# Attention scores of a gated cross-attention block: three split products become one float32 product, and the mask row is converted batch by batch

## The chip, the cores and the metric

The kernel runs on one core of one Trainium2 chip. The metric is the device time of one execution in microseconds (us). The kernel before takes 729.08 us (median of 3 runs, 728.45 to 731.57).

## The reference

A Flamingo-style block on x of shape (64, 128, 128) with a context of (64, 77, 96): gated cross-attention, then a gated top-2 mixture of 8 experts. Everything is float32. The part that the change touches is the score matrix of each batch with its mask.

```
q = (layernorm(x) @ Wq)   -> 16 heads of 8      k, v = (context @ Wk), (context @ Wv)
scores = einsum('bhid,bhjd->bhij', q, k) * 8 ** -0.5            # per batch: 16 x 128 x 77
scores = where(context_mask[:, None, None, :], scores, -finfo.max)
attn   = softmax(scores);  out = (attn @ v).reshape(...) @ Wo
x = x + tanh(g_xattn) * out
x = x + tanh(g_ffn) * ffn(layernorm(x))        # top 2 of 8 experts, gate * sigmoid(gate) * value
```

## The kernel before

The program has two long stages and a short last one. The first (`attend`, lines 616 to 1017) does attention, the second layernorm and the routing for the 64 batches; the second (`experts`, lines 385 to 507) runs 135 tiles of 128 tokens through their experts; the last adds the two expert results of each token. The change touches `attend` alone.

`attend` is a software pipeline written out by hand. In step s each engine works on several batches at once: scores of batch s, values, keys and query of batch s + 2 (`vkq`), softmax numerators and the product with the values of batch s - 1, output projection of batch s - 2, layernorm of batches s + 4 and s - 3, routing of batches s - 5 to s - 8. `s.has(lag)` says whether batch s + lag exists. Steps -4 to 11 and 56 to 71 are unrolled; steps 12 to 55 are a hardware loop whose body holds four steps. Every engine runs its own list of instructions strictly in the order of the code; `need(engine, s, signal, step)` is a wait on a semaphore that another engine (or the same one) counts up once a batch. Inside the loop the values waited for come from registers, so the sequencer of the engine spends a few register instructions on them.

How the scores are made before (lines 777 to 796 on TensorE, 999 to 1012 on VectorE):

- The 16 heads are 4 groups of 4 heads. Group g has the 32 rows 32g to 32g + 31 of q and k (4 heads of 8), and its own PSUM bank `ps_s[:, g]` of 4 x 77 = 308 columns. The key operand `kbd` is block-shaped: four copies of k, each multiplied by a 0/1 column `khead`, so one product with 32 contracted rows gives the 4 heads side by side.
- The mask term: once at the start ScalarE converts the whole mask from uint8 to bfloat16 (L693, 128 x 4928, 0 or -3.39e38). For each batch four bfloat16 matmuls (L788) multiply a 128 x 128 matrix `first_b`, whose first row is ones and the rest zero, with the mask row, and so write the mask into the four banks (`start=True`).
- The scores themselves are split so that fast `float32r` products keep float32 accuracy: VectorE masks off the low bits of k and q (L1008, `kq_high`), subtracts (L1011, `kq_low`), and spreads the high part of k (L329, `kbd` part 0); GpSimd spreads the low part (L329, `kbd` part 1); ScalarE copies the high part of q (L737, `q_high`). TensorE then adds high x high, high x low and low x high: 3 rounds of 4 matmuls, one for each group, round by round (L793).
- A float32 matmul of this program (L802 to L805, L816, L850 and others) is written as one instruction in the code and stands in the profile as two weight loads and two matmuls; a `float32r` one (L793) and a bfloat16 one (L788) stand as one of each. The transposes (L816, L824, L827, L836, L839) also stand as one.

In a step TensorE's list is: mask (L788), scores (L793), `vkq` (L802 to L805), transposes of `prob` (L816, L824), of `onorm` (L827) and of the two layernorm results (L836, L839), the product with the values (L850, L855), output projection (L867), router (L869) and ranks (L874). The transposes L816 write the bank that `onorm` (VectorE, L957) reads, so they wait for `onorm_done`; L912, the first VectorE instruction of a step, waits for `wo_done`, which the last L874 signals. VectorE's list goes on with L920, L927, L932, L940, L943, L946, L957 (`onorm`), statistics and routing, then the row maximum (L988), the subtraction (L996, `sub_done`), and the split L1008, L1011, L329 of batch s + 2. The mask matmul of step s waits for `sub_done` of step s - 1 and for the operands of the split.

Of the kernel before, what the change touches and what calls it, by code (L numbers as in the profile page):

```python
# [5 lines left out]
P = 128  # L6
ALU = mybir.AluOpType
ACT = mybir.ActivationFunctionType
F32 = mybir.dt.float32
F32R = mybir.dt.float32r  # L10
BF16 = mybir.dt.bfloat16
# [8 lines left out]
GROUPS = 4  # L20
# [4 lines left out]
GATE_EPS = 1e-8  # L25
HIGH = 0xFFFFF000
MASKED = 3.3895313892515355e38


def flamingo_block(nc, x, ctx_in, mask, g_xattn, g_ffn, wq, wk, wv, wo, wg, w11, w12, w2, out):  # L30
# [20 lines left out]
    with ExitStack() as es:  # L51
# [61 lines left out]

        mask_u8 = sb("mask_u8", [P, NB * M], U8)
        mask_b = sb("mask_b", [P, NB, M], BF16)
        ones_b = sb("ones_b", [P, P], BF16)
        first_b = sb("first_b", [P, P], BF16)
        band = sb("band", [P, HEADS])
# [6 lines left out]
        vkq = sb("vkq", [P, 2, 2 * D + M + P])  # L125
        kq_high = sb("kq_high", [P, 2, M + P])
        kq_low = sb("kq_low", [P, 2, M + P], F32R)
        q_high = sb("q_high", [P, 2, P], F32R)
        kbd = sb("kbd", [P, 2, 2, HPG, M], F32R)
        vbd = sb("vbd", [P, UNROLL, 2, HEADS, VW])  # L130
# [32 lines left out]
        const_pool = sem("const_pool")  # L163
        mask_done = sem("mask_done")
        s_wo = sem("s_wo")
# [63 lines left out]
        xn2_done = sem("xn2_done")  # L229
        high_done = sem("high_done")  # L230
        low_done = sem("low_done")
        qh_done = sem("qh_done")
        kh_done = sem("kh_done")
        kl_done = sem("kl_done")
        vbd_done = sem("vbd_done")
# [34 lines left out]
        def run(eng, plan, step, before_loop=lambda: None, turn=lambda j, looped: None):  # L270
# [27 lines left out]
            m8_kept: (-6,), pick_done: (-6,), row8_done: (-7,), prow_done: (-7,), next_done: (-7,), dest_done: (-8,),  # L298
            tok_done: (-8,), high_done: (2,), qh_done: (1,), low_done: (2,), kh_done: (2,), kl_done: (1,), vbd_done: (1,),

# [22 lines left out]
        XN = len(XC) - 1  # L323
        EARLY, VALUES, ROUTING = 5, 6, 10

        def spread_keys(eng, s, lag, part):

            k = s.par(lag)
            return eng.tensor_tensor(out=kbd[:, k, part, :, :], in0=(kq_high, kq_low)[part][:, k, 0:M].unsqueeze(1).to_broadcast([P, HPG, M]),  # L329
                                     in1=khead[:, :].unsqueeze(2).to_broadcast([P, HPG, M]), op=ALU.mult)  # L330

        with ExitStack() as ps_es:
# [212 lines left out]
            def _(pool):  # L545
# [14 lines left out]
                def constants_of_values():  # L560
                    pool.memset(vhead[:, :, :], 1.0).then_inc(const_pool, 1)
                    pool.memset(vbd[:, :, :, :, :], 1.0).then_inc(const_pool, 1)
                    pool.memset(ones_b[:, :], 1.0)
                    pool.memset(first_b[:, :], 0.0).then_inc(const_pool, 1)
                    pool.wait_ge(const_pool, 3)
                    pool.memset(first_b[0:1, :], 1.0).then_inc(const_pool, 1)

                    v = vhead[:, 0, :].rearrange("p (a b) -> p a b", b=2)
                    pool.affine_select(out=v[:, :, 0], in_=v[:, :, 0], compare_op=ALU.is_ge, fill=0.0,
                                       base=KA - 1, pattern=[[0, HEADS // 2]], channel_multiplier=-1)  # L570
                    pool.affine_select(out=v[:, :, 1], in_=v[:, :, 1], compare_op=ALU.is_ge, fill=0.0,
                                       base=-KA, pattern=[[0, HEADS // 2]], channel_multiplier=1)

                    w = vhead[:, 1, :].rearrange("p (a b) -> p a b", b=HPC)
                    pool.affine_select(out=w, in_=w, compare_op=ALU.is_ge, fill=0.0,
                                       base=0, pattern=[[0, NC_B], [-KB, HPC]], channel_multiplier=1).then_inc(const_pool, 1)
                    pool.wait_ge(const_pool, 5)
# [38 lines left out]
                def step(s):  # L616
# [3 lines left out]
                    if s.at(1):  # L620
                        constants_of_routing()
                    if s.has(1):

                        need(pool, s, sc_done, -1)
                        need(pool, s, low_done, -1)
                        spread_keys(pool, s, 1, 1).then_inc(kl_done, 1)
                    if s.has(1):
# [47 lines left out]
            def _(act):  # L675
# [6 lines left out]
                for b in range(FIRST + 6):  # L682
                    load_ctx(Step(attend, 0, b, False), 0)
                act.dma_start(mask_u8[:, :], mask.rearrange("b m -> (b m)").unsqueeze(0).to_broadcast([P, NB * M])).then_inc(s_mask, 16)
                act.dma_start(gains[:, 0:1], g_xattn.unsqueeze(0).to_broadcast([P, 1])).then_inc(s_g, 16)
                act.dma_start(gains[:, 1:2], g_ffn.unsqueeze(0).to_broadcast([P, 1])).then_inc(s_g, 16)

                def step(s):
                    if s.at(-2):

                        act.wait_ge(s_mask, 16)
                        act.wait_ge(const_dve, 2)
                        act.activation(mask_b[:, :, :].rearrange("p b m -> p (b m)"), mask_u8[:, :], ACT.Identity,  # L693
                                       bias=unmasked[:, 0:1], scale=MASKED).then_inc(mask_done, 1)
                    if s.at(-1):
# [20 lines left out]
                    if s.has(2):  # L716
                        need(act, s, vkq_done)

                        need(act, s, vbd_done, -1)
                        need(act, s, low_done, -2)  # L720
                        act.activation(vkq[:, s.par(2), :], ps_t[:, 0:2 * D + M + P], ACT.Copy).then_inc(vkq_copied, 1)  # L721
# [11 lines left out]
                    if s.has(1):  # L733

                        need(act, s, sc_done, -1)
                        need(act, s, high_done, -1)
                        act.activation(q_high[:, s.par(1), :], kq_high[:, s.par(1), M:], ACT.Copy).then_inc(qh_done, 1)  # L737
                    if s.has(-5):
# [24 lines left out]
            def _(pe):  # L763
# [3 lines left out]
                def step(s):  # L767
# [3 lines left out]
                    if s.at(0):  # L771
                        pe.wait_ge(mask_done, 1)
                        pe.wait_ge(const_pool, VALUES)
                        pe.wait_ge(s_wo, 2 * 16)
                    if s.at(6):
                        pe.wait_ge(const_pool, ROUTING)
                    if s.has(0):

                        k = s.par(0)
                        need(pe, s, low_done, -2)  # L780
                        need(pe, s, kh_done, -2)
                        need(pe, s, kl_done, -1)
                        need(pe, s, qh_done, -1)
                        need(pe, s, sub_done, -1)
                        bias = mask_b[:, bass.ds(s.n(0), 1), :] if s.looped else mask_b[:, s.n(0):s.n(1), :]

                        for g in range(GROUPS):
                            pe.matmul(ps_s[:, g, 0:SW], first_b[:, :], bias.to_broadcast([P, HPG, M]), start=True, stop=False)  # L788

                        for q_part, k_part in ((0, 0), (0, 1), (1, 0)):  # L790
                            for g in range(GROUPS):
                                rows_g = slice(g * GR, (g + 1) * GR)
                                last = pe.matmul(ps_s[:, g, 0:SW], (q_high[rows_g, k, :], kq_low[rows_g, k, M:])[q_part],  # L793
                                                 kbd[rows_g, k, k_part, :, :].rearrange("p h m -> p (h m)"),
                                                 start=False, stop=(q_part == 1))
                        last.then_inc(sc_done, 1)
# [84 lines left out]
            def _(dve):  # L881
# [12 lines left out]
                def step(s):  # L894
# [104 lines left out]
                    if s.has(2):  # L999


                        need(dve, s, sc_done)
                        need(dve, s, kl_done, -1)
                        need(dve, s, qh_done, -1)
                        need(dve, s, vkq_copied)
                        k = s.par(2)
                        both = vkq[:, k, 2 * D:2 * D + M + P]
                        dve.tensor_scalar(out=kq_high[:, k, :].bitcast(U32), in0=both.bitcast(U32), scalar1=HIGH, scalar2=None,  # L1008
                                          op0=ALU.bitwise_and).then_inc(high_done, 1)
                        need(dve, s, high_done)  # L1010
                        dve.tensor_tensor(out=kq_low[:, k, :], in0=both, in1=kq_high[:, k, :], op=ALU.subtract).then_inc(low_done, 1)  # L1011
                        spread_keys(dve, s, 2, 0).then_inc(kh_done, 1)

# [139 lines left out]
```

## Time and profile before

| | us |
|---|---|
| median of 3 runs | 729.08 |
| the profiled execution, its own time | 729.22 |
| span in its trace | 727.4 |
| TensorE (PE) busy | 629.6 (87%) |
| TensorE weight loads (PEld) busy | 584.7 (80%) |
| VectorE (DVE) busy | 572.1 (79%) |
| GpSimd (POOL) busy | 507.0 (70%) |
| ScalarE (ACT) busy | 427.2 (59%) |

The span is that of one profiled execution; 1.8 us of its own time lie around it. Busy times overlap, and a matmul's duration holds its latency, so that starts of successive matmuls say more than durations. `attend` takes the first 430 us or so, the experts the stretch to about 695 us, the last sum the rest. Batch periods are read as the distance between the first L788 of successive steps.

### The profile page before, as it was taken

Reading aid. Unit: us, or ns where it says so; the run is one execution under the profiler, and the core shown is the slowest. Engines: PE = TensorE matmul, PEld = TensorE weight load, DVE = VectorE, ACT = ScalarE, POOL = GpSimd, SP = SyncE. Lnnn points to the kernel's source line nnn. Section 1 sums busy time; section 2 is a strip of 40 time slices with the busy share of each in tenths; the row PEclk is TensorE's granted clock in tenths of the full one; section 3 lists DMA queues with packets and bytes.
Section 4 is the critical chain, followed back from the end, with each engine's and each line's share of the span. In section 5 each row is a group of like instructions: output and inputs, shape, how many; then the busy total and the mean of one; then the engine's idle time right before and its main releaser. Section 6 shows DMA issues by size and latency. Waiting matters only on the chain. (4 is left out here: it accounts for less than half of the span.)

```text
span 727.4 us, 21653 instructions
## 1 busy us (share of the span) xinstructions
PE 629.6 (87%) x5915; PEld 584.7 (80%) x5916; DVE 572.1 (79%) x1889; ACT 427.2 (59%) x1052; POOL 507.0 (70%) x973
## 2 busy tenths in 40 slices
PE   3899999999999999999999982099999999999400
PEld 2799999999999999999999882099999999998300
DVE  3788999999999999999999953556787778665477
ACT  5467777777777777777777752134444444443174
POOL 5533777877777777777787766548888888878600
PEclk9999999999999999999999985589999999999755
DMA  8900111111111111111111000223333333322199
GB/s 231 290 19 18 36 38 35 38 39 39 35 37 36 33 39 39 38 35 35 33 39 35 24 20 28 67 67 88 92 86 89 85 88 90 88 81 78 33 352 341
DMA packets 60552, 54.77 MB, mean 75 GB/s; under 512 B 9261, under 2 KB 51058, under 8 KB 60512
## 3 DMA queue, kind: packets, MB, share of 16 engines
q1 hardware_dynamic: 44224, 30.18, 14.6%
q0 software_dynamic: 8416, 17.06, 7.0%
q10 hardware_dynamic: 7872, 7.06, 3.4%
q8 instruction: 18, 0.29, 0.2%
q14 instruction: 22, 0.18, 0.1%
HBM read 32.01 MB, written 22.71 MB: 75 GB/s over the span
## 5 line engine op out<-in xcount | busy, mean ns | idle before, releaser
L665 POOL DMA_INDIRECT expert_in<-pay,dest x128 | 130.5, 1020 | 52.9 <-issue 51.8
L410 POOL DMA_INDIRECT expert_out<-ye,to x135 | 136.4, 1010 | 31.0 <-POOL to L406 18.5
L447 PE MATMUL ps_s<-xeT,w1e 128*128 128x128 f32 x1080 | 145.8, 278 | 0.3
L447 PEld LDWEIGHTS ps_s<-xeT,w1e 128*128 128x128 f32 x1080 | 132.9, 194 | 2.5 <-issue 1.9
L850 PE MATMUL ps_ao<-vbd,probT 128*128 128x54 f32 x1024 | 123.9, 275 | 0.0
L850 PEld LDWEIGHTS ps_ao<-vbd,probT 128*128 128x128 f32 x1024 | 121.0, 194 | 1.1
L426 ACT ACTIVATE sg<-ps_s 128x256 f32<-128x256 f32 x135 | 51.7, 383 | 89.1 <-PE ps_s L447 87.8
L491 DVE TENSOR_TENSOR ff<-sg,ps_s 128x256 f32<-128x256 f32 x135 | 56.8, 421 | 56.5 <-ACT sg L426 37.1
L996 DVE TENSOR_TENSOR prob<-ps_s,smax 128x1024 f32<-128x1024 f32 (+1 forms) x128 | 96.4, 794 | 2.2
L721 ACT ACTIVATE vkq<-ps_t 128x461 f32<-128x461 f32 x64 | 35.6, 557 | 102.7 <-PE ps_t L805 96.0
L988 DVE TENSOR_REDUCE smax<-ps_s 128x16 f32<-128x1232 f32 x64 | 91.5, 1429 | 2.3 <-PE ps_s L793 2.3
L715 ACT ACTIVATE prob<-prob 128x1232 f32<-128x1232 f32 x64 | 77.9, 1217 | 0.2 <-DVE prob L996 0.2
L505 DVE TENSOR_SCALAR w1e<-w_s 128x512 f32 x135 | 72.6, 539 | 5.2 <-PE ps_s L447 2.4
L639 POOL TENSOR_TENSOR rstd<-vare,neg_half 128x2 f32<-128x2 f32 x71 | 50.7, 713 | 27.5 <-DVE vare L974 27.5
L329 POOL TENSOR_TENSOR kbd<-kq_low,khead 128x308 fp32r<-128x308 f32 x64 | 46.5, 727 | 25.6 <-DVE kq_low L1011 24.4
L788 PE MATMUL ps_s<-mask_b,first_b 128*128 (+1 forms) x256 | 45.7, 301 | 1.6 <-DVE kbd L329 0.9
L406 POOL TENSOR_TENSOR to<-xe,no_row 128x1 uint32<-128x1 uint32 x135 | 34.4, 255 | 16.5 <-DVE ye L498 13.8
L912 DVE SCALAR_TENSOR_TENSOR x_all<-ps_bw,gains,x_all 128x128 f32 (+1 forms) x64 | 22.5, 351 | 27.1 <-PE ps_bw L874 23.5
L458 PE MATMUL ps_ao<-w_s,ff 128*128 x272 | 42.3, 278 | 1.1 <-DVE ye L498 1.0
L724 ACT ACTIVATE probT<-ps_ao 128x512 f32<-128x512 f32 x64 | 37.9, 593 | 5.6 <-PE ps_ao L816 5.6
L816 PE MATMUL ps_ao<-ident,prob 128*128 128x128 f32 x256 | 39.0, 275 | 2.2 <-DVE onorm L957 2.2
L458 PE MATMUL ps_bw<-w_s,ff 128*128 x268 | 40.9, 275 | 0.0
(152 smaller groups left out, 1602.6 us busy)
## 6 DMA issues: line engine op xcount, KB each, us to landing
xe<-expert_in SPq DMA_DIRECT2D x135, 66.0 KB
yk<-expert_out SPq DMA_DIRECT2D x32, 256.0 KB, 6.1
ctxT<-in_ctx ACTq DMA_DIRECT2D x64, 96.0 KB, 1.9
out<-x_all SPq DMA_DIRECT2D x16, 256.0 KB, 6.1
expert_out<-ye,to POOLq DMA_INDIRECT x135
w_s<-in_L_ffn_W SPq DMA_DIRECT2D x2, 1024.0 KB, 10.7
expert_in<-pay,dest POOLq DMA_INDIRECT x128, 2.4
w_s<-in_L_ffn_W SPq DMA_DIRECT2D x8, 128.0 KB, 5.7
```

What stands on the lines that cost most here:

```text
L410: pool.indirect_dma_start(out=expert_out[:, :], out_offset=bass.IndirectOffsetOnAxis(ap=to[:, s.slot(-3), :], axis=0), in_=ye[:, s.slot(-3 ...
L426: act.activation(sg[:, s.par(0), :], ps_h[:, s.slot(0), 0:I], ACT.Silu).then_inc(silu_done, 1)
L447: last = pe.matmul(ps_h[:, s.slot(0), c * P:(c + 1) * P], w1e[:, s.slot(0), c * P:(c + 1) * P], xeT[:, s.slot(0), :], start=True, stop=True)
L458: last = pe.matmul(ps_y[s.par(0)][:, 0:D], ff[:, s.slot(-2), c * P:(c + 1) * P], w2_s[:, bass.ds(e, 1), c, :].rearrange("p a n -> p (a n)" ...
L491: dve.tensor_tensor(out=ff[:, s.slot(0), :], in0=sg[:, s.par(0), :], in1=ps_h[:, s.slot(0), I:2 * I], op=ALU.mult).then_inc(f_done, 1)
L505: dve.tensor_scalar(out=w1e[:, s.slot(2), :], in0=w1_s[:, bass.ds(e, 1), :].rearrange("p a n -> p (a n)"), scalar1=1.0, scalar2=None, op0= ...
L639: pool.tensor_tensor(out=rstd[:, k, :], in0=vare[:, k, :], in1=neg_half[:, :], op=ALU.pow).then_inc(rstd_done, 1)
L665: pool.indirect_dma_start(out=expert_in[:, :], out_offset=bass.IndirectOffsetOnAxis(ap=dest[:, s.slot(-8), c:c + 1], axis=0), in_=pay[:, s ...
L715: act.activation(prob[:, s.par(-1), :], prob[:, s.par(-1), :], ACT.Exp).then_inc(exp_done, 1)
L850: pe.matmul(ps_o[:, :, 2 * c * VW:2 * (c + 1) * VW], probT[:, c * P:(c + 1) * P], vb[:, 0, 2 * c:2 * c + 2, :].rearrange("p h d -> p (h d) ...
L988: dve.tensor_reduce(out=smax[:, s.par(0), :].rearrange("p (g h) -> p g h", g=GROUPS), in_=sc, axis=AX_X, op=ALU.max).then_inc(max_done, 1)
L996: last = dve.tensor_tensor(out=part, in0=sc[:, :, :, lo:hi], in1=top.to_broadcast([P, GROUPS, HPG, hi - lo]), op=ALU.subtract)
```

## The change

Each batch's scores are one float32 product for each head group: 4 matmuls (8 in the profile's way of counting, each with a weight load) take the place of 12, with `vkq` itself as the query operand and a `kbd` of float32 with one part. L1008, L1011, the ScalarE copy L737 and the GpSimd L329 go, and with them `kq_high`, `kq_low`, `q_high`; VectorE keeps one spreading of the keys, now straight from `vkq`. The order of the four products is group by group, as before within a round.

The mask is no longer converted as a whole. In each step, in the place of L737, ScalarE converts the 77 entries of one batch into a ring `mrow` of four rows; the mask matmul of group g takes one contracted row, partition 32g of `mrow` and of a matrix of ones. `first_b` and two memsets of it go. Waits: TensorE waits for `kbd_done`, `sub_done` and `mrow_done`; ScalarE's `vkq` copy waits for `kbd_done` instead of `low_done`.

```
-        mask_b = sb("mask_b", [P, NB, M], BF16)
+        mrow = sb("mrow", [P, UNROLL, M], BF16)
-        first_b = sb("first_b", [P, P], BF16)
-        kq_high = sb("kq_high", [P, 2, M + P])
-        kq_low = sb("kq_low", [P, 2, M + P], F32R)
-        q_high = sb("q_high", [P, 2, P], F32R)
-        kbd = sb("kbd", [P, 2, 2, HPG, M], F32R)
+        kbd = sb("kbd", [P, 2, HPG, M])
...
@@ gpsimd
-                    pool.memset(first_b[:, :], 0.0).then_inc(const_pool, 1)
-                    pool.wait_ge(const_pool, 3)
-                    pool.memset(first_b[0:1, :], 1.0).then_inc(const_pool, 1)
...
-                        need(pool, s, sc_done, -1)
-                        need(pool, s, low_done, -1)
-                        spread_keys(pool, s, 1, 1).then_inc(kl_done, 1)
...
@@ scalar
                     if s.at(-2):
-
                         act.wait_ge(s_mask, 16)
                         act.wait_ge(const_dve, 2)
-                        act.activation(mask_b[:, :, :].rearrange("p b m -> p (b m)"), mask_u8[:, :], ACT.Identity,
-                                       bias=unmasked[:, 0:1], scale=MASKED).then_inc(mask_done, 1)
...
-                        need(act, s, low_done, -2)
+                        need(act, s, kbd_done, -2)
                         act.activation(vkq[:, s.par(2), :], ps_t[:, 0:2 * D + M + P], ACT.Copy).then_inc(vkq_copied, 1)
...
-                        need(act, s, sc_done, -1)
-                        need(act, s, high_done, -1)
-                        act.activation(q_high[:, s.par(1), :], kq_high[:, s.par(1), M:], ACT.Copy).then_inc(qh_done, 1)
+                        need(act, s, sc_done, -3)
+
+                        row = mask_u8[:, bass.ds(s.n(1), 1), :] if s.looped else mask_u8[:, s.n(1):s.n(2), :]
+                        act.activation(mrow[:, s.slot(1), :], row.rearrange("p a m -> p (a m)"), ACT.Identity,
+                                       bias=unmasked[:, 0:1], scale=MASKED).then_inc(mrow_done, 1)
...
@@ tensor
-                        need(pe, s, low_done, -2)
-                        need(pe, s, kh_done, -2)
-                        need(pe, s, kl_done, -1)
-                        need(pe, s, qh_done, -1)
+                        need(pe, s, kbd_done, -2)
                         need(pe, s, sub_done, -1)
-                        bias = mask_b[:, bass.ds(s.n(0), 1), :] if s.looped else mask_b[:, s.n(0):s.n(1), :]
+                        need(pe, s, mrow_done, -1)
 
                         for g in range(GROUPS):
-                            pe.matmul(ps_s[:, g, 0:SW], first_b[:, :], bias.to_broadcast([P, HPG, M]), start=True, stop=False)
-
-                        for q_part, k_part in ((0, 0), (0, 1), (1, 0)):
-                            for g in range(GROUPS):
-                                rows_g = slice(g * GR, (g + 1) * GR)
-                                last = pe.matmul(ps_s[:, g, 0:SW], (q_high[rows_g, k, :], kq_low[rows_g, k, M:])[q_part],
-                                                 kbd[rows_g, k, k_part, :, :].rearrange("p h m -> p (h m)"),
-                                                 start=False, stop=(q_part == 1))
+                            r = g * GR
+                            pe.matmul(ps_s[:, g, 0:SW], ones_b[r:r + 1, :],
+                                      mrow[r:r + 1, s.slot(0), :].unsqueeze(1).to_broadcast([1, HPG, M]), start=True, stop=False)
+
+                        for g in range(GROUPS):
+                            rows_g = slice(g * GR, (g + 1) * GR)
+                            last = pe.matmul(ps_s[:, g, 0:SW], vkq[rows_g, k, 2 * D + M:2 * D + M + P],
+                                             kbd[rows_g, k, :, :].rearrange("p h m -> p (h m)"), start=False, stop=True)
                         last.then_inc(sc_done, 1)
...
@@ vector
-                        need(dve, s, kl_done, -1)
-                        need(dve, s, qh_done, -1)
                         need(dve, s, vkq_copied)
                         k = s.par(2)
-                        both = vkq[:, k, 2 * D:2 * D + M + P]
-                        dve.tensor_scalar(out=kq_high[:, k, :].bitcast(U32), in0=both.bitcast(U32), scalar1=HIGH, scalar2=None,
-                                          op0=ALU.bitwise_and).then_inc(high_done, 1)
-                        need(dve, s, high_done)
-                        dve.tensor_tensor(out=kq_low[:, k, :], in0=both, in1=kq_high[:, k, :], op=ALU.subtract).then_inc(low_done, 1)
-                        spread_keys(dve, s, 2, 0).then_inc(kh_done, 1)
+                        dve.tensor_tensor(out=kbd[:, k, :, :], in0=vkq[:, k, 2 * D:2 * D + M].unsqueeze(1).to_broadcast([P, HPG, M]),
+                                          in1=khead[:, :].unsqueeze(2).to_broadcast([P, HPG, M]), op=ALU.mult).then_inc(kbd_done, 1)
```

The order of the instructions changes at two places that matter. On TensorE, one step from the last matmul of the step before to the first transpose; before (each row is one instruction of the code, so a float32 one is one row):

```order
L867 MATMUL ps_bw<-wo_s,probT 128x128 [waits xt_copied,wo_taken,pb_copied,pc_copied]
L788 MATMUL ps_s<-mask_b,first_b 128x308 [waits qh_done,kl_done,sub_done,kh_done,low_done]
L788 MATMUL ps_s<-mask_b,first_b 128x308 x3
L793 MATMUL ps_s<-kbd,q_high 128x308 x8
L793 MATMUL ps_s<-kbd,kq_low 128x308 x4
L802 MATMUL ps_t<-wv_s,ctxT 128x128 [waits s_ctx1,xt_copied]
L803 MATMUL ps_t<-wv_s,ctxT 128x128
L804 MATMUL ps_t<-ctxT,wk_s 128x77
L805 MATMUL ps_t<-xt,wq_s 128x128
L816 MATMUL ps_ao<-ident,prob 128x128 [waits onorm_done,exp_done]
```

and with the change:

```order
L839 MATMUL ps_bw<-wo_s,probT 128x128 [waits xt_copied,wo_taken,pb_copied,pc_copied]
L761 MATMUL ps_s<-mrow,ones_b 128x308 [waits mrow_done,sub_done,kbd_done]
L761 MATMUL ps_s<-mrow,ones_b 128x308 x3
L766 MATMUL ps_s<-kbd,vkq 128x308 x4
L774 MATMUL ps_t<-wv_s,ctxT 128x128 [waits s_ctx1,xt_copied]
L775 MATMUL ps_t<-wv_s,ctxT 128x128
L776 MATMUL ps_t<-ctxT,wk_s 128x77
L777 MATMUL ps_t<-xt,wq_s 128x128
L788 MATMUL ps_ao<-ident,prob 128x128 [waits onorm_done,exp_done]
```

Twelve score matmuls have become four, nothing else on TensorE has moved. On ScalarE, at the start of the program (steps -3 to -1), before:

```order
L711 ACTIVATE xn<-x_all,shift,rstd 128x128 [waits shift_done]
L732 ACTIVATE xt<-ps_t 128x256 [waits xt_done]
L679 DMA ctxT<-in_ctx 96x256
L693 ACTIVATE mask_b<-mask_u,unmasked 128x4928 [waits const_dve,s_mask]
L711 ACTIVATE xn<-x_all,shift,rstd 128x128 [waits shift_done]
L721 ACTIVATE vkq<-ps_t 128x461 [waits vkq_done]
```

and with the change:

```order
L685 ACTIVATE xn<-x_all,shift,rstd 128x128 [waits shift_done]
L706 ACTIVATE xt<-ps_t 128x256 [waits xt_done]
L656 DMA ctxT<-in_ctx 96x256
L685 ACTIVATE xn<-x_all,shift,rstd 128x128 [waits shift_done,const_dve,s_mask]
L695 ACTIVATE vkq<-ps_t 128x461 [waits vkq_done]
```

The long conversion is gone, and the layernorm activation that stood behind it keeps the wait for the mask's transfer.

## Rows read from the trace of the kernel before

**Rows 1.** The page, part 1: busy time and share of the span.
```profile
PE 629.6 (87%) x5915; PEld 584.7 (80%) x5916; DVE 572.1 (79%) x1889; ACT 427.2 (59%) x1052; POOL 507.0 (70%) x973
```

**Rows 2.** Windows: start:end, length; busy of PE, PEld, DVE, ACT, POOL; clock; DMA share.
```profile
36.00:409.00 373.00, 373.00 (x3775) 341.51 (x3774) 342.41 (x1204) 278.19 (x640) 275.86 (x552) 1.00 0.11 34
```

**Rows 3.** Timeline of PE, one step of the loop: start, duration, engine, line, operation.
```profile
307.39 0.19 PE L874 MATMUL ps_bw<-pick,ones_b 128*128 128x8 bf16 x2
307.44 0.69 PE L788 MATMUL ps_s<-mask_b,first_b 128*128 x4
308.06 0.56 PE L793 MATMUL ps_s<-kbd,q_high 32*128 32x308 f32 x8
308.44 0.32 PE L793 MATMUL ps_s<-kbd,kq_low 32*128 32x308 f32 x4
308.70 0.49 PE L802 MATMUL ps_t<-wv_s,ctxT 96*128 96x128 f32 x2
309.02 0.39 PE L803 MATMUL ps_t<-wv_s,ctxT 96*128 96x128 f32 x2
309.69 0.27 PE L816 MATMUL ps_ao<-ident,prob 128*128 128x128 f32 x1
```

**Rows 4.** Timeline of PE cut at 308.25 us: the first round of scores alone.
```profile
308.06 0.42 PE L793 MATMUL ps_s<-kbd,q_high 32*128 32x308 f32 x4
```

**Rows 5.** Three lines from 300 to 400 us: durations min/median/max in ns.
```profile
L793 PE MATMUL ps_s<-kbd,kq_low x64: 294/298/304, 302.0 to 397.9; 32*128 32x308 f32 x64
...
L802 PE MATMUL ps_t<-wv_s,ctxT x32: 275/326/378, 302.2 to 398.4; 96*128 96x128 f32 x32
...
L804 PE MATMUL ps_t<-ctxT,wk_s x32: 232/254/275, 302.8 to 398.8; 96*128 96x77 f32 x32
```

**Rows 6.** Timeline of PE: first mask matmuls of step 2 and of step 61.
```profile
33.22 0.56 PE L788 MATMUL ps_s<-mask_b,first_b 128*128 128x308 bf16 x3
...
409.63 0.56 PE L788 MATMUL ps_s<-mask_b,first_b 128*128 128x308 bf16 x3
```

**Rows 7.** Timeline of DVE around the end of one step and the start of the next.
```profile
312.73 0.26 DVE L1008 TENSOR_SCALAR kq_high<-vkq 128x205 uint32<-128x205 uint32 x1
313.02 0.37 DVE L1011 TENSOR_TENSOR kq_low<-vkq,kq_high 128x205 fp32r<-128x205 f32 x1
...
314.10 0.35 DVE L912 SCALAR_TENSOR_TENSOR x_all<-ps_bw,gains,x_all 128x128 f32 x1 [0.32 <-PE ps_bw L874]
```

**Rows 8.** Timelines: onorm on DVE, first transpose's weight load, first and third step.
```profile
302.73 0.29 DVE L957 TENSOR_TENSOR onorm<-ps_ao,rden 128x128 f32<-128x128 f32 x1 [0.22 <-DVE m L946]
...
303.10 0.14 PEld L816 LDWEIGHTS ps_ao<-ident,prob 128*128 128x128 f32 x1
...
315.31 0.29 DVE L957 TENSOR_TENSOR onorm<-ps_ao,rden 128x128 f32<-128x128 f32 x1
...
315.96 0.14 PEld L816 LDWEIGHTS ps_ao<-ident,prob 128*128 128x128 f32 x1
```

**Rows 9.** Timelines of ACT and POOL in the loop: what the split costs them.
```profile
311.93 0.34 ACT L737 ACTIVATE q_high<-kq_high 128x128 fp32r<-128x128 f32 x1
...
308.43 0.72 POOL L329 TENSOR_TENSOR kbd<-kq_low,khead 128x308 fp32r<-128x308 f32 x1
```

**Rows 10.** Timelines of ACT and POOL at the start of the program.
```profile
8.39 4.40 ACT L693 ACTIVATE mask_b<-mask_u,unmasked 128x4928 bf16<-128x4928 uint8 x1 [1.19 <-DMA mask_u<-in_mask_BxS_bf]
12.70 0.48 ACT L711 ACTIVATE xn<-x_all,shift,rstd 128x128 f32<-128x128 f32 x1
...
9.40 0.20 POOL L642 TENSOR_TENSOR shift<-neg_mean,rstd 128x2 f32<-128x2 f32 x1
```

**Rows 11.** Timeline of PE: the first scores of the program.
```profile
18.57 1.19 PE L788 MATMUL ps_s<-mask_b,first_b 128*128 128x308 bf16 x4 [0.76 <-ACT q_high L737]
...
20.76 0.80 PE L802 MATMUL ps_t<-wv_s,ctxT 96*128 96x128 f32 x2
```

**Rows 12.** Timeline of PE: the transposes after the last but one scores.
```profile
417.64 0.30 PE L816 MATMUL ps_ao<-ident,prob 128*128 128x128 f32 x1 [0.33 <-DVE onorm L957]
```

More of the change, by code:

```diff
@@ L9 @@
 F32 = mybir.dt.float32
-F32R = mybir.dt.float32r
 BF16 = mybir.dt.bfloat16
@@ L25 @@
 GATE_EPS = 1e-8
-HIGH = 0xFFFFF000
 MASKED = 3.3895313892515355e38
@@ L111, in flamingo_block @@
         yk = sb("yk", [P, YR, TOPK, CB, D])
-        mask_u8 = sb("mask_u8", [P, NB * M], U8)
-        mask_b = sb("mask_b", [P, NB, M], BF16)
+        mask_u8 = sb("mask_u8", [P, NB, M], U8)
+        mrow = sb("mrow", [P, UNROLL, M], BF16)
         ones_b = sb("ones_b", [P, P], BF16)
-        first_b = sb("first_b", [P, P], BF16)
         band = sb("band", [P, HEADS])
@@ L163, in flamingo_block @@
         const_pool = sem("const_pool")
-        mask_done = sem("mask_done")
+        mrow_done = sem("mrow_done")
         s_wo = sem("s_wo")
@@ L229, in flamingo_block @@
         xn2_done = sem("xn2_done")
[L230 to L234, printed above, removed]
+        kbd_done = sem("kbd_done")
         vbd_done = sem("vbd_done")
@@ L298, in flamingo_block @@
             m8_kept: (-6,), pick_done: (-6,), row8_done: (-7,), prow_done: (-7,), next_done: (-7,), dest_done: (-8,),
-            tok_done: (-8,), high_done: (2,), qh_done: (1,), low_done: (2,), kh_done: (2,), kl_done: (1,), vbd_done: (1,),
+            tok_done: (-8,), mrow_done: (1,), kbd_done: (2,), vbd_done: (1,),
             xe_done: (2,), xe_copied: (2,), h_done: (0,), silu_done: (0,), f_done: (0,), w1_copied: (2,),
@@ L323, in flamingo_block @@
         XN = len(XC) - 1
[L324 to L330, printed above, removed]
+        EARLY, VALUES, ROUTING = 5, 4, 8
         with ExitStack() as ps_es:
@@ L563, in constants_of_values @@
                     pool.memset(ones_b[:, :], 1.0)
-                    pool.memset(first_b[:, :], 0.0).then_inc(const_pool, 1)
-                    pool.wait_ge(const_pool, 3)
-                    pool.memset(first_b[0:1, :], 1.0).then_inc(const_pool, 1)
+                    pool.wait_ge(const_pool, 2)
                     v = vhead[:, 0, :].rearrange("p (a b) -> p a b", b=2)
@@ L576, in constants_of_values @@
                                        base=0, pattern=[[0, NC_B], [-KB, HPC]], channel_multiplier=1).then_inc(const_pool, 1)
-                    pool.wait_ge(const_pool, 5)
+                    pool.wait_ge(const_pool, 3)
                     pool.affine_select(out=w, in_=w, compare_op=ALU.is_ge, fill=0.0,
@@ L621, in step @@
                         constants_of_routing()
-                    if s.has(1):
-                        need(pool, s, sc_done, -1)
-                        need(pool, s, low_done, -1)
-                        spread_keys(pool, s, 1, 1).then_inc(kl_done, 1)
                     if s.has(1):
@@ L683, in _ @@
                     load_ctx(Step(attend, 0, b, False), 0)
-                act.dma_start(mask_u8[:, :], mask.rearrange("b m -> (b m)").unsqueeze(0).to_broadcast([P, NB * M])).then_inc(s_mask, 16)
+                act.dma_start(mask_u8[:, :, :].rearrange("p b m -> p (b m)"), mask.rearrange("b m -> (b m)").unsqueeze(0).to_broadcast([P, NB * M])).then_inc(s_mask, 16)
                 act.dma_start(gains[:, 0:1], g_xattn.unsqueeze(0).to_broadcast([P, 1])).then_inc(s_g, 16)
@@ L771, in step @@
                     if s.at(0):
-                        pe.wait_ge(mask_done, 1)
                         pe.wait_ge(const_pool, VALUES)
```

## The prediction

> **What bounds the kernel now.** I read the busy times first [rows 1]: TensorE leads with 87%, VectorE follows with 79%. An average over stages says little, so next the windows: from 36 to 409 us, nearly the whole of the attention stage, TensorE is busy for 373.00 of 373.00 us at a granted clock of 1.00, VectorE for 342 [rows 2]. In that stretch the period of a batch is 6.38 us: the first mask matmul of step 2 starts at 33.22 and that of step 61 at 409.63, 59 periods in 376.4 us [rows 6]. The timeline of one step shows TensorE's matmuls starting one behind the other without a wait [rows 3], while VectorE stands idle for 0.32 us until TensorE's last rank matmul lets it start its next step [rows 7]. So in steps 2 to 61 TensorE's own list sets the pace, 60 times, and the change has to be costed by the time that its list takes, not by what the other engines save. Outside that stretch the start of the program (before 33 us) is a chain across engines, and the change touches that too.
>
> **The stretch that changes on TensorE.** Four mask matmuls start at 307.44, the first two rounds of scores at 308.06, the third at 308.44, the `vkq` matmuls at 308.70 [rows 3]: 1.26 us. What it is made of:
> - A matmul of 128 x 128 rows blocks the array: the mask's four start 0.13 us apart (group of 0.69 us, one of them 0.30, so 0.39 from first to last), 0.52 for the four.
> - Matmuls of different head groups run side by side. The first round of four is a group of only 0.42 us [rows 4], and the eight of the first two rounds plus their weights take 0.38 until the third begins. A round is 0.13 us (308 columns as long as one mask matmul), the first weight load 0.11 beside it.
> - Where the size of the tile in the array changes, from 128 rows to 32 and back, there is a gap: 0.62 less 0.52, so 0.10 ahead of the scores; 0.26 less 0.13, so 0.13 behind them.
>
> Now the new list. **Mask:** one contracted row in each 32-row tile, so the four can run side by side like a round: 0.13. The gap of 0.10 stands ahead of them instead of behind, with some 0.03 of weight load. Together 0.26 in the place of 0.62. The float32 weights (0.11) load under the mask round. **Scores:** the first step is how long one pass of a float32 product takes. The shortest record of such a pass is 275 ns with 128 columns and 232 with 77 [rows 5]: 43 ns for 51 columns, 0.84 ns each. The `float32r` pass has 294 ns with 308 columns [rows 5]; taking off the 168 ns that do not depend on columns (275 less 128 x 0.84) leaves 126, or 0.41 a column. A float32 pass thus streams at half the rate, 0.26 us for 308 columns, and a product has two passes.
>
> The second step decides the sign: how eight passes of 0.26 fall on four head groups. The code gives each product as one instruction, and the rows show that both passes of a product stand together before the next product's (L802 x2, then L803 x2) [rows 3]. Group 0's second pass cannot start before its first has streamed. Matmuls start in the order of the list in every row that I have, and if that holds here, group 1's first pass starts only together with group 0's second, group 1's second with group 2's first, and so on: a staircase of five stages, 5 x 0.26 = 1.30 us, instead of two. Before, the rounds were written in the order that hides this. No row before tests whether a matmul may pass a waiting one of another group, so both ends have to stand: 0.52 if it may, 1.30 if not, 2.08 if float32 passes of different groups do not overlap at all. I take 1.30.
>
> The Trainium skill, "TensorE: Matmul & The Clock Gate", section "The mechanism", says that weight loads may be pulled ahead but that matmuls start and end strictly in program order; by that rule the sum is the one with 1.30. The same page's section "Measured speedup vs the span model" gives four row tiles a speedup of 3.07; an estimate by it would be 8 x 0.26 / 3.07 = 0.68 us for the scores, and a faster kernel, the first rival below.
>
> Sum for a warm step: 0.10 + 0.03 + 0.13 + 1.30 + 0.10 = 1.66 us against 1.26, so +0.40, times 60 steps = **+24.0 us**. (With 0.13 for the last gap and no weight load exposed it is the same.)
>
> **The start.** ScalarE converts the whole mask in 4.40 us, and the layernorm activation behind it begins at 12.70 [rows 10]. With the conversion gone it can begin at 8.39 by its own list, but it needs the shift of GpSimd, done at 9.60 [rows 10]. That is 3.1 us earlier, and everything behind follows: **-3.1**. The next limit there, transfers of x and context, is the reason to take not more. The first two steps' scores run at nearly half speed: mask to `vkq` takes 2.19 us [rows 11] against 1.26. At twice the warm times the new stretch takes about 0.05 + 0.26 + 5 x 0.52 + 0.2 = 3.1, and there ScalarE and VectorE wait for it: 2 x 0.9 = **+1.8**.
>
> **The end of the stage.** The last two steps have no `vkq` work, and the transposes wait 0.33 us for `onorm` [rows 12]; the gap between scores and transposes is large enough for the longer scores: 0.
>
> **The others.** VectorE saves L1008 and L1011, about 0.58 us a step from the first's start to the start of the spreading [rows 7]; GpSimd saves 0.72 and ScalarE exchanges 0.34 for an activation of 77 elements, which I take as the same [rows 9]. None of them sets the pace [rows 2, 7], so 0 us each; VectorE will idle 0.32 + 0.58 + 0.40 a step instead of 0.32. The new waits replace five by three, on results that are older than a step's slack: `mrow` of the next batch is made in the place of `q_high`, which never held TensorE in the loop. If that cover were gone, its price would be the 0.34 [rows 9] a step.
>
> Sum against the profiled execution: 729.2 + 24.0 - 3.1 + 1.8 = 751.9, and the median of the runs (729.08) lies 0.14 below that execution, so **752 us**.
>
> **Rivals.**
> - *Two rounds.* A free head group need not wait for a busy one, or the first passes of all groups go first. The scores then take 0.52, the stretch 0.88, so TensorE's list is 0.38 shorter. Not all of it comes out, since the transposes then meet `onorm`: its end lies only 0.08 us ahead of the transposes' weight load in the first step of the loop body and 0.36 in the third [rows 8], and that chain begins at the rank matmuls, which do not move. Of 0.38 the loop's first step keeps 0, the second perhaps 0.15, the other two 0.3: 44 steps give 8. The 16 unrolled ones give up to 6.1, the cold two 1.3, the start 3.1: 729.2 - 18.5 = 711. For it: the rounds of [rows 4] are side by side. Against: those rounds were written in that order. This is the case on the other side; its point of decision is whether a group's first pass starts before group 0's second.
> - *One after another.* Float32 passes of different groups do not overlap. Eight stages: another 3 x 0.26 x 60 = 47 us and 3 at the start: 802. Against it: `float32r` reads operands of the same width side by side.
> - *Mask not side by side.* One-row tiles run in turn: +0.39 x 60 = 23, so 775.
> - *A mixture near zero.* The staircase overlaps by more than a stage, or the gaps vanish, and the gain at the start cancels it: 727 to 731.
>
> **Chances.** Staircase 0.66, two rounds 0.20, one after another 0.07, mask in turn 0.04, near zero 0.03. A measurement can tell about 0.5% (3.6 us) from no change. Faster 0.20, same 0.03, slower 0.77. The staircase's own range is 744 to 757 (the pass at 0.25 to 0.27, the start's gain between 0 and 4.4, the cold steps between 0 and 2); the range for 8 in 10 has to reach to the two rounds: **708 to 758**.
>
> **What would show it.** In the changed kernel's timeline the eight score passes should take 1.3 us from the first start to the `vkq` weights, with starts in five steps 0.26 apart, two at each of the middle ones; the mask round should be one group of about 0.3; mask to `vkq` 1.5 to 1.6; the period near 6.78; VectorE's wait at the step's start near 1.3 us; ScalarE's second layernorm activation at about 9.6. Passes that start all four together, or a wait of the transposes for `onorm` in the loop, would make it the first rival; starts 0.26 apart eight times the second.

## The result and the profile after

The changed kernel takes 707.44 us (median of 4 runs, 707.29 to 708.33), the kernel before 729.44 on the same chip: ratio 0.969, 95% interval 0.965 to 0.973. The forecast was 752 us and slower; the measured time lies just below the range, near the first rival (711). The profiled execution took 707.55 us with a span of 705.8, so 21.6 us less than the span of 727.4 before.

Part 1 of the page of the changed kernel, then its windows (columns as in [rows 2]):

```profile
PE 606.9 (86%) x5659; PEld 561.8 (80%) x5660; DVE 523.5 (74%) x1761; ACT 431.0 (61%) x1051; POOL 464.1 (66%) x907
```

```profile
100.00:350.00 250.00, 248.33 (x2475) 224.60 (x2467) 209.76 (x777) 199.81 (x445) 176.37 (x367) 1.00 0.12 38
```

TensorE is no longer busy for the whole window, as it was in [rows 2]: something else has begun to hold it. The timeline of PE over one step of the loop:

```profile
302.79 0.19 PE L846 MATMUL ps_bw<-pick,ones_b 128*128 128x8 bf16 x2
302.91 0.32 PE L761 MATMUL ps_s<-mrow,ones_b 1*128 1x308 bf16 x4
303.06 0.69 PE L766 MATMUL ps_s<-kbd,vkq 32*128 32x308 f32 x8
303.68 0.49 PE L774 MATMUL ps_t<-wv_s,ctxT 96*128 96x128 f32 x2
```

The same view with the window cut at 303.2, and then begun at 303.5, which sets the two rounds of the scores apart:

```profile
303.06 0.43 PE L766 MATMUL ps_s<-kbd,vkq 32*128 32x308 f32 x4
```

```profile
303.32 0.43 PE L766 MATMUL ps_s<-kbd,vkq 32*128 32x308 f32 x4
```

Eight passes, and they start four and four, 0.26 us apart. They are the two passes of each group's product side by side with those of the other groups; no staircase. From the mask to `vkq` it is 0.77 us, with 0.10 of gap ahead of the mask (the last rank matmul starts at 302.81, the mask at 302.91), against 1.26 with next to no gap [rows 3]. TensorE's list is thus some 0.4 us shorter. The four one-row mask matmuls are one group of 0.32, where the 128-row ones were 0.69.

The first mask matmuls of steps 2, 12, 56 and 61 in the timeline of PE:

```profile
27.88 0.31 PE L761 MATMUL ps_s<-mrow,ones_b 1*128 1x308 bf16 x4
...
86.76 0.31 PE L761 MATMUL ps_s<-mrow,ones_b 1*128 1x308 bf16 x4
...
358.34 0.31 PE L761 MATMUL ps_s<-mrow,ones_b 1*128 1x308 bf16 x4
...
388.23 0.32 PE L761 MATMUL ps_s<-mrow,ones_b 1*128 1x308 bf16 x4
```

The 59 periods that took 376.4 us [rows 6] take 360.35. The 44 of the loop (in the kernel before from 96.07 to 377.77, 6.40 each) take 6.17 each, the 15 unrolled ones 5.92 instead of 6.31. So a step gains 0.39 us outside the loop and only 0.23 in it. The other 5.5 us: 5.3 by step 2 (33.22 before, 27.88 now), the rest behind step 61. Why the loop gains less stands in two timelines of the same step, VectorE's and the weight loads', and in the waits from 100 to 350 us:

```profile
303.13 0.35 DVE L884 SCALAR_TENSOR_TENSOR x_all<-ps_bw,gains,x_all 128x128 f32 x1 [0.80 <-PE ps_bw L846]
304.35 0.29 DVE L929 TENSOR_TENSOR onorm<-ps_ao,rden 128x128 f32<-128x128 f32 x1
```

```profile
304.75 0.14 PEld L788 LDWEIGHTS ps_ao<-ident,prob 128*128 128x128 f32 x1
```

```profile
DVE x_all L884 <- PE ps_bw L846: 32.4, 41, 0.8
...
PEld ps_ao L788 <- DVE onorm L929: 2.4, 10, 0.2
```

VectorE waits 0.80 us at the start of a step for the rank matmuls (0.32 before [rows 7]), and the transposes' weight load comes 0.11 us after `onorm`'s end. The list of waits names it for only one of the four steps of the loop body (10 times in the window); in the others the gap of the weight loads is too short to be listed. The sign is the distance itself: in all 44 steps of the loop it is 0.05 us in the first step of the body and 0.11 in the other three, the same to 0.002 us, where before it was 0.08 to 0.36 [rows 8] and varied. A distance that no longer varies is that of an engine that waits. The start, in the timelines of ACT and PE:

```profile
9.21 0.49 ACT L685 ACTIVATE xn<-x_all,shift,rstd 128x128 f32<-128x128 f32 x1 [1.94 <-POOL shift L619]
```

```profile
15.18 0.45 PE L761 MATMUL ps_s<-mrow,ones_b 1*128 1x308 bf16 x4 [0.81 <-ACT mrow L712]
15.39 1.26 PE L766 MATMUL ps_s<-kbd,vkq 32*128 32x308 f32 x8
16.58 0.80 PE L774 MATMUL ps_t<-wv_s,ctxT 96*128 96x128 f32 x2
```

The activation behind the conversion moved from 12.70 [rows 10] to 9.21, released by GpSimd's shift; the first scores from 18.57 to 15.18, and mask to `vkq` there takes 1.40 instead of 2.19 [rows 11].

### The profile page after: what moved, and what is told of

Read it like the earlier page. It is cut to its first block and busy times, and to the rows that moved or that the text cites. A ratio compares the mean times of both kernels' runs of the same rounds, so it can differ in the third digit from the quotient of the medians.

```text
span 705.8 us, 20730 instructions
## 1 busy us (share of the span) xinstructions
PE 606.9 (86%) x5659; PEld 561.8 (80%) x5660; DVE 523.5 (74%) x1761; ACT 431.0 (61%) x1051; POOL 464.1 (66%) x907
## 5 line engine op out<-in xcount | busy, mean ns | idle before, releaser
L822 PE MATMUL ps_ao<-vbd,probT 128*128 128x54 f32 x1024 | 121.6, 272 | 0.0
L884 DVE SCALAR_TENSOR_TENSOR x_all<-ps_bw,gains,x_all 128x128 f32 (+1 forms) x64 | 22.5, 351 | 55.8 <-PE ps_bw L846 52.9
L788 PE MATMUL ps_ao<-ident,prob 128*128 128x128 f32 x256 | 41.1, 284 | 5.1 <-DVE onorm L929 3.4
L766 PE MATMUL ps_s<-kbd,vkq 32*128 32x308 f32 x512 | 45.2, 426 | 0.0
L609 POOL TENSOR_TENSOR vbd<-vkq,vhead 128x256 f32<-128x256 f32 x64 | 41.0, 641 | 5.1 <-ACT vkq L695 3.8
L774 PEld LDWEIGHTS ps_t<-wv_s,ctxT 96*128 96x128 f32 x128 | 19.8, 195 | 28.4 <-issue 27.7
```

What stands on the lines that cost most here:

```text
L766: last = pe.matmul(ps_s[:, g, 0:SW], vkq[rows_g, k, 2 * D + M:2 * D + M + P], kbd[rows_g, k, :, :].rearrange("p h m -> p (h m)"), start=Fa ...
L822: pe.matmul(ps_o[:, :, 2 * c * VW:2 * (c + 1) * VW], probT[:, c * P:(c + 1) * P], vb[:, 0, 2 * c:2 * c + 2, :].rearrange("p h d -> p (h d) ...
```

## The experiments

Times are medians; a ratio is to runs of the kernel before on the same chip, with its 95% interval. The part of the program behind step 61, nearly all of it untouched by the edits, took between 312.8 and 323.0 us in the traces, so where two kernels are compared below, the start of step 61 is given beside the median.

**1. Who may start first.** The kernel before, its rounds written group by group:

```
-                        for q_part, k_part in ((0, 0), (0, 1), (1, 0)):
-                            for g in range(GROUPS):
+                        for g in range(GROUPS):
+                            for q_part, k_part in ((0, 0), (0, 1), (1, 0)):
```

> The kernel before, with its twelve score matmuls written group by group (three for group 0, then three for group 1, ...) instead of round by round. Theory 1 (a matmul of a free head group starts although one of another group written ahead of it still waits): the stretch from mask to vkq stays at 1.26 us and the time at 729 us, within 2 us. Theory 2 (matmuls start in the order of the list, and only the two passes of a float32 product are treated otherwise): a staircase of 9 stages of 0.13 us instead of 3, so 0.79 us more in 60 steps, 777 us.

731.28 us, ratio 1.0025 (1.0008 to 1.0041). The timeline of PE of one step; the last row is from the same view cut at 173.87:

```profile
173.11 0.69 PE L788 MATMUL ps_s<-mask_b,first_b 128*128 x4
173.73 0.58 PE L793 MATMUL ps_s<-kbd,q_high 32*128 32x308 f32 x8
174.12 0.33 PE L793 MATMUL ps_s<-kbd,kq_low 32*128 32x308 f32 x4
174.38 0.38 PE L802 MATMUL ps_t<-wv_s,ctxT 96*128 96x128 f32 x1
```

```profile
173.73 0.43 PE L793 MATMUL ps_s<-kbd,q_high 32*128 32x308 f32 x4
```

In the list group 3's first matmul stands behind nine others, of which six cannot start before an earlier one of their own group; four start together at 173.73 all the same, and the whole takes 1.27 us as before. The staircase (777 us) is excluded: what waits for its own group lets matmuls of free groups past. That every engine takes its list strictly in the order of the code, as the description of the kernel has it, does not hold for TensorE's matmuls here. By the Trainium skill, "TensorE: Matmul & The Clock Gate", section "The mechanism", only weight loads are pulled ahead and matmuls start in program order; this run and the changed kernel do not agree, and the measurement decides. The slight cost of 0.25% may be the looser start of each round (0.03 us across the four instead of 0.01); that is not shown.

**2. The plain product alone.** The changed kernel with the old mask:

```
-                            r = g * GR
-                            pe.matmul(ps_s[:, g, 0:SW], ones_b[r:r + 1, :],
-                                      mrow[r:r + 1, s.slot(0), :].unsqueeze(1).to_broadcast([1, HPG, M]), start=True, stop=False)
+                            pe.matmul(ps_s[:, g, 0:SW], first_b[:, :], bias.to_broadcast([P, HPG, M]), start=True, stop=False)
```

together with `mask_b`, `first_b` and the conversion L693 as before.

> The changed kernel with the mask of the kernel before (whole conversion at the start, four 128-row mask matmuls), so the plain float32 product alone. If the product in two rounds takes 0.52 us and its first weight load stands uncovered (0.11) behind the change of tile size, the stretch from mask to vkq is 1.35 us against 1.26: 60 steps give 5 us more, 734 to 736 us. If the plain product and the VectorE and GpSimd work that it saves are what made the kernel faster: 716 us or less.

733.30 us, ratio 1.0046 (1.0028 to 1.0065). One step in the timeline of PE:

```profile
187.87 0.69 PE L759 MATMUL ps_s<-mask_b,first_b 128*128 x4
188.49 0.80 PE L763 MATMUL ps_s<-kbd,vkq 32*128 32x308 f32 x8
189.22 0.38 PE L771 MATMUL ps_t<-wv_s,ctxT 96*128 96x128 f32 x1
```

The stretch is 1.35 us, as expected (the time came out just below the 734 to 736 forecast for it). From the first score matmul to `vkq` it takes 0.73 us, where the three `float32r` rounds take 0.64 [rows 3]. By itself the plain product is a small loss on TensorE, and the time is no shorter although it takes work from VectorE, GpSimd and ScalarE.

**3. The mask alone.** The kernel before with the ring and the one-row tiles; L737 stays, the ring's activation comes behind it:

```
-                            pe.matmul(ps_s[:, g, 0:SW], first_b[:, :], bias.to_broadcast([P, HPG, M]), start=True, stop=False)
+                            r = g * GR
+                            pe.matmul(ps_s[:, g, 0:SW], ones_b[r:r + 1, :],
+                                      mrow[r:r + 1, s.slot(0), :].unsqueeze(1).to_broadcast([1, HPG, M]), start=True, stop=False)
```

> The kernel before with the ring and the one-row mask tiles, but its three float32r rounds and its split operands kept. If the mask is the gain: stretch from mask to vkq 0.65 to 0.70 us, 3.4 us off at the start, and the loop held by the wait for onorm as in the changed kernel, with VectorE now near its own limit: 708 to 712 us. If the product is the gain: 724 us or more.

719.59 us, ratio 0.984 (0.981 to 0.986). Timeline of PE:

```profile
182.96 0.32 PE L790 MATMUL ps_s<-mrow,ones_b 1*128 1x308 bf16 x4
183.00 0.56 PE L796 MATMUL ps_s<-kbd,q_high 32*128 32x308 f32 x8
183.39 0.31 PE L796 MATMUL ps_s<-kbd,kq_low 32*128 32x308 f32 x4
183.63 0.49 PE L805 MATMUL ps_t<-wv_s,ctxT 96*128 96x128 f32 x2
```

The stretch is 0.67 us, shorter than the changed kernel's 0.77, as expected. The time is not: 12 us above the changed kernel (step 61 at 397.12 against 388.23), outside both forecasts. The mask tiles are the gain on TensorE, but with the split kept something else holds the step at 6.31 us in the loop. Runs 6 to 8 are about that.

**4. The start alone.** The kernel before with the ring, read by all 128 rows:

```
-                            pe.matmul(ps_s[:, g, 0:SW], first_b[:, :], bias.to_broadcast([P, HPG, M]), start=True, stop=False)
+                            pe.matmul(ps_s[:, g, 0:SW], first_b[:, :],
+                                      mrow[:, s.slot(0), :].unsqueeze(1).to_broadcast([P, HPG, M]), start=True, stop=False)
```

> The kernel before with the mask row converted batch by batch into the ring, but still added by four 128-row matmuls: the start alone. The first mask matmul should come 3.4 us earlier (about 15.2 us instead of 18.57) and nothing else change: 726 us (ratio 0.995). If ScalarE's additional activation of each step costs something in the loop, which I do not expect: 729 or more.

727.51 us, ratio 0.9977 (0.9957 to 0.9997): about 1.7 us, clear of zero but short of 3.4. The trace shows the first mask matmul 2.8 us earlier (15.76, here behind `q_high` and the ring's activation), step 2 2.4 us earlier (30.80 against 33.22), and the step in the loop unchanged at 6.40. The interval reaches from 0.2 to 3.1 us, so the 2.4 of the trace agree with it and the 3.4 of the forecast do not:

```profile
15.76 1.19 PE L789 MATMUL ps_s<-mrow,first_b 128*128 128x308 bf16 x4 [1.01 <-ACT mrow L738]
```

**5. `onorm` earlier.** The changed kernel; VectorE's L899, L904 and L929 go ahead of L884, since the product with the values, which they need, is done before the rank matmuls. A copy of 128 x 4 takes the waits that L929 had carried.

```
+                    if s.has(-2):
+                        need(dve, s, pv_done, -1)
+                        dve.reciprocal(out=rden[:, s.par(0), :], in_=o[:, :, HD]).then_inc(rden_done, 1)
...
+                    if s.has(-2):
+                        need(dve, s, rden_done)
+                        dve.tensor_tensor(out=onorm[:, s.par(-2), :, :], ...).then_inc(onorm_done, 1)
                     if s.has(-3):
                         need(dve, s, wo_done, -1)
                         dve.scalar_tensor_tensor(out=rows(x_all, s, -3), ...
```

> The changed kernel with VectorE's reciprocal, first statistics and onorm ahead of L884 (which waits for TensorE's rank matmuls) instead of behind, plus one small copy of four columns that carries the waits of the statistics. Theory: the part of TensorE's shorter list that did not come out (periods of 6.09 to 6.26 us in the loop against about 5.90 without the wait) goes to the transposes' wait for onorm. Then the wait vanishes, 44 steps of 0.26 us and 12 of 0.08 come out: 694 to 698 us. Rival: another wait takes its place (the copy of wo's results on VectorE, or sub_done ahead of the mask): 702 us or more.

696.49 us, ratio 0.956 (0.952 to 0.960), the fastest kernel here and faster than both. First mask matmuls of steps 12 and 56, then the weight load of the transposes in one step:

```profile
86.81 0.31 PE L762 MATMUL ps_s<-mrow,ones_b 1*128 1x308 bf16 x4
...
349.93 0.31 PE L762 MATMUL ps_s<-mrow,ones_b 1*128 1x308 bf16 x4
```

```profile
302.05 0.27 DVE L894 TENSOR_TENSOR onorm<-ps_ao,rden 128x128 f32<-128x128 f32 x1
302.32 0.35 DVE L900 SCALAR_TENSOR_TENSOR x_all<-ps_bw,gains,x_all 128x128 f32 x1
```

```profile
303.73 0.25 PEld L789 LDWEIGHTS ps_ao<-ident,prob 128*128 128x128 f32 x2
```

The loop's period is 5.98 us (263.12 / 44), 0.42 below the kernel before, which is the whole of what TensorE's list became shorter: from the router matmul (L869 before, L841 in the changed kernel) to `vkq` it is 1.50 us before and 1.08 in the changed kernel. `onorm` now ends as L900 begins, 1.4 us ahead of the transposes. Step 61 starts at 379.68, 8.5 us before that of the changed kernel; the rest of the 11 us between the medians lies behind it, where the edit changes nothing.

**6 to 8. The work of the split put back.** Into the changed kernel, results unused: L1008 and L1011 on VectorE and the spreading of 308 columns on GpSimd (6), VectorE's alone (7), GpSimd's alone (8).

```
+                        dve.tensor_scalar(out=junk_h[:, k, :].bitcast(U32), in0=both.bitcast(U32), scalar1=0xFFFFF000, ...)
+                        dve.tensor_tensor(out=junk_l[:, k, :], in0=both, in1=junk_h[:, k, :], op=ALU.subtract)
...
+                        pool.tensor_tensor(out=junk_k[:, k, :, :], in0=junk_l[:, k, 0:M].unsqueeze(1).to_broadcast([P, HPG, M]),
+                                           in1=khead[:, :].unsqueeze(2).to_broadcast([P, HPG, M]), op=ALU.mult).then_inc(junp_done, 1)
```

In run 8 GpSimd reads `vkq` in the place of `junk_l`, so its instruction need not wait for VectorE's.

> The changed kernel with the split's work put back on VectorE (masking 205 columns, subtracting 205) and on GpSimd (spreading 308), its results unused. Theory: neither sets the pace, so the saving on these engines is worth nothing by itself: 707 to 710 us, with VectorE's wait at the step's start shorter by 0.6 us. Rival: the saving on VectorE is part of the gain: 714 us or more.

> The changed kernel with only VectorE's two operations of the split put back (GpSimd's not). e6_split_kept, with both, took 717.5 us instead of 707.4 and VectorE no longer waited at the step's start. If VectorE is what became the pace: 715 to 718 us, loop period 6.25 to 6.35 us. If it was GpSimd, or VectorE's waits for GpSimd: 707 to 710 us.

> The changed kernel with only GpSimd's spreading of 308 columns put back. GpSimd is 66% busy in the changed kernel and was not waited for: 706 to 709 us. If GpSimd's work was the reason for e6_split_kept: 715 us or more.

| back in the changed kernel | us | ratio (interval) | loop period, us | step 61 at |
|---|---|---|---|---|
| nothing | 707.44 | 0.969 (0.965 to 0.973) | 6.17 | 388.23 |
| both | 717.48 | 0.983 (0.979 to 0.986) | 6.33 | 397.37 |
| VectorE's | 706.37 | 0.969 (0.966 to 0.972) | 6.15 | 388.30 |
| GpSimd's | 710.36 | 0.974 (0.970 to 0.978) | 6.18 | 389.95 |

Both together cost 10 us, so the first theory (nothing) fell; but VectorE's 0.58 us of work alone cost nothing, which the second did not expect either. GpSimd's alone ended between its two forecasts; its interval overlaps that of the changed kernel. The groups of VectorE's lines from 100 to 350 us tell why. First both, then VectorE's, then GpSimd's (busy, mean ns | idle before):

```profile
L956 DVE TENSOR_SCALAR vare<-mv 128x2 f32<-128x2 f32 x40 | 15.4, 386 | 0.0
L894 DVE SCALAR_TENSOR_TENSOR x_all<-ps_bw,gains,x_all 128x128 f32 x40 | 13.8, 346 | 0.0
L955 DVE TENSOR_SCALAR neg_mean<-mv 128x2 f32<-128x2 f32 x40 | 12.6, 314 | 0.0
L963 DVE TENSOR_TENSOR pick<-iota_e,ix 128x16 bf16<-128x16 f32 x39 | 10.8, 277 | 0.0
```

```profile
L887 DVE SCALAR_TENSOR_TENSOR x_all<-ps_bw,gains,x_all 128x128 f32 x41 | 14.4, 351 | 8.3 <-PE ps_bw L849 8.3
L956 DVE TENSOR_TENSOR pick<-iota_e,ix 128x16 bf16<-128x16 f32 x41 | 6.9, 169 | 0.0
L948 DVE TENSOR_SCALAR neg_mean<-mv 128x2 f32<-128x2 f32 x41 | 6.8, 166 | 0.0
L949 DVE TENSOR_SCALAR vare<-mv 128x2 f32<-128x2 f32 x41 | 6.7, 162 | 0.0
```

```profile
L957 DVE TENSOR_TENSOR pick<-iota_e,ix 128x16 bf16<-128x16 f32 x41 | 24.9, 608 | 0.0
L949 DVE TENSOR_SCALAR neg_mean<-mv 128x2 f32<-128x2 f32 x41 | 22.2, 541 | 0.0
...
L950 DVE TENSOR_SCALAR vare<-mv 128x2 f32<-128x2 f32 x41 | 6.4, 156 | 0.0
```

Three tiny operations, `neg_mean`, `vare` and `pick`, take 0.50 us a step together without GpSimd's spreading (in the changed kernel too), 0.98 with both, 1.31 with GpSimd's alone. VectorE's need in the changed kernel is 6.17 less the wait of 0.80, so 5.37 us a step. With 0.58 more it has 5.95 and a wait of 0.2 left (second fence). With 0.81 of longer tiny operations it has 6.18: the wait is gone, but the period is still the same. With 0.58 and 0.48 the sum is 6.43, 0.1 above the 6.33 measured, and now VectorE is late: its first instruction of a step starts 0.46 us or more after the last rank matmul starts, instead of 0.31 to 0.33, and `onorm` and the transposes are late with it. The waits of run 6 from 100 to 350 us name the transposes, and of VectorE only its own `onorm`, so it does not wait for a result of GpSimd:

```profile
PE ps_ao L798 <- DVE onorm L939: 6.3, 29, 0.5
DVE onorm L939 <- DVE m L928: 4.4, 20, 0.2
```

Run 3, which keeps the split too, has the same sign: step 61 at 397.12 and a period of 6.31. One step of run 6, in the timelines of DVE and POOL, shows how a tiny operation gets long:

```profile
178.85 0.61 DVE L963 TENSOR_TENSOR pick<-iota_e,ix 128x16 bf16<-128x16 f32 x1
```

```profile
178.78 0.63 POOL L619 TENSOR_TENSOR vbd<-vkq,vhead 128x256 f32<-128x256 f32 x1
```

An operation on 16 columns begins 0.07 us after GpSimd's and ends 0.05 after it. The rest of the trace is like it: from 100 to 350 us of the changed kernel and of runs 3, 6, 7 and 8, whenever one of the three operations took over 0.25 us it ended within 0.12 us of the end of a GpSimd operation, and whenever it met none it took at most 0.17. Some that met one stayed short. By the Trainium skill, "SBUF — State Buffer", section "SBUF: two separate sides", a VectorE instruction in a two-port mode, or one with two SBUF inputs beside a GpSimd instruction that reads SBUF, and the GpSimd instruction exclude each other for the whole instruction; the rows agree.

**9. The same move in the kernel before.** Edit 5 applied there.

> The kernel before with the same move of reciprocal, first statistics and onorm ahead of L912 as in e5_onorm_first, nothing else. In the kernel before the transposes' weight load stands 0.08 to 0.36 us behind onorm's end and TensorE's list sets the pace, so the wait costs nothing there: 727 to 731 us. Rival (the move is a gain by itself, whatever the scores): 722 us or less.

727.11 us, ratio 0.9986 (0.9966 to 1.0005), the loop at 6.40: no gain. The wait for `onorm` is worth removing only once TensorE's list is shorter. Runs 5 and 9 together show that this wait is what held the changed kernel's loop.

## Why the prediction was wrong

- **What bounds the kernel**: right. TensorE's list set the pace; shortening it shortened the step.
- **The mask**: right. 0.10 of gap, a round side by side, and 0.77 us for mask and scores where the first rival's arithmetic, 0.88, gives 0.78 without that gap.
- **The pass of a float32 product**: right, 0.26 us.
- **How eight passes fall on four groups**: wrong, and this step gave the sign. "Matmuls start in the order of the list in every row that I have" was true of rows in which no matmul had a free group to start in; I carried it to a case that those rows did not test, and gave it two chances in three. Run 1 tests it: a free group does not wait. The scores take 0.52 us, not the 1.30 of the sum, and TensorE's step became 0.4 us shorter instead of 0.40 longer.
- **The start**: near. -3.4 us to the first scores instead of -3.1. From mask to `vkq` the first two steps then gained 0.8 each instead of losing 0.9, with the same cause as the step above.
- **The rival "two rounds"** gave 711. Its mechanism was right, and so was the reason for the lost part of the gain: the transposes wait for `onorm`. How the loss falls on the four steps of the body was not: the forecast kept 0, 0.15, 0.3 and 0.3 of the gain, the periods became 0.27, 0.11, 0.28 and 0.28 shorter (medians from step to step), why is open. Sizes in us: 3.4 at the start (forecast 3.1), 10.1 in the loop (8), 5.9 in 15 unrolled periods (6.1), about 2 in the cold steps (1.3).
- **"The others: 0 us each"**: right for the kernel that I forecast and wrong for the real one. With TensorE 0.4 us shorter, the work of VectorE and GpSimd together is worth 10 us of the 22 (run 6): 0.58 us of VectorE's own and 0.48 of its tiny operations that GpSimd holds up. So the parts do not add: the plain product alone +3.7 us, the mask alone -10, both -22.

What stays open: how far ahead in the list TensorE looks for a matmul that can start (run 1 shows past nine matmuls and their loads), and the 0.1 us a step between VectorE's sum in run 6 and its period.

## What to carry to other kernels

Float32 products with 32 contracted rows in different 32-row tiles ran side by side here even though each is written with both its passes together, so with four tiles the order of the rounds need not be arranged by hand (run 1: 0.25%); a single-row term belongs in such a tile too, since the four 128-row matmuls took 0.52 us and the four one-row tiles 0.15 (302.91 to 303.06). When the engine that sets the pace gets shorter, look at the next wait with its slack in us (0.08 to 0.36 here) before counting the gain, and see whether the producer can be moved up: here that was worth another 8.5 us by step 61 (11 between the medians). Take work off the engine next in line in the same edit, as a part that gains nothing alone may be half of what the whole gives.

## What was not expected of the hardware

- Matmuls of free row tiles start ahead of waiting ones written before them (run 1: four starts within 0.03 us at 173.73 where list order would spread them over six stages; changed kernel: eight passes in two rounds).
- VectorE operations of 2 to 16 columns take 0.16 us or up to 0.6 us, the long ones ending with a GpSimd operation beside them (means of 169 and 608 ns for `pick`). The profile counts the held time as VectorE's work: with only GpSimd's instruction put back (run 8), VectorE is busy 239.71 of 250 us instead of 209.76. It costs time only when VectorE has no slack.
